# An adapter, a router and eight experts on one core: order of loads, constants, copies and weight pieces changed

### Which function is being tuned?

```python
# x: (8, 256, 256) f32; 8 batches; D = 256
x = hidden_states                                     # adapter, weights picked by language id of the batch
h = relu(x @ W1[lang] + b1[lang])                     # 256 -> 64
x = x + h @ W2[lang] + b2[lang]                       # 64 -> 256
xn = layernorm(x) * gamma[lang] + beta[lang]
logits = xn @ W_router + b_router                     # 8 experts, top 2, softmax over the two
for e in range(8):
    y = relu(xn @ W1[e] + b1[e]) @ W2[e] + b2[e]      # 256 -> 1024 -> 256
    out += y * w[:, e:e+1]
return x_in + out
```

### What was edited?

- The loads of experts 0 to 2 move back among the loads of rows and adapters: half an expert behind batches 2 and 3 each, expert 1 behind batch 5, the rest behind batch 7.
- TensorE and ScalarE no longer await all 14 constants before they start; each awaits what it needs, and the first two norm tables are issued before most of the constants are made.
- In the batch pipeline, two turns (j = 0 on ScalarE, j = 1 on TensorE) have another order.
- Behind the tables' products TensorE runs 12 idle products (`keep_warm`), and VectorE takes `norm_bound(0)` and the register loads of the first region at other places.
- In the tiles ScalarE copies the next tile's rows between the two `relu`s, and splits the high piece that it used to split one tile later.

```diff
@@ -245,6 +245,7 @@
...
         ident_ready = sem("ident_ready")
+        hid_one = sem("hid_one")
@@ -336,7 +337,6 @@
...
         PIECES_FIRST = PIECES
-        EARLY = 3
@@ -357,10 +357,9 @@
...
-            def load_expert(e):
-                for w in range(2):
-                    cols = slice(w * W1N, (w + 1) * W1N)
-                    sp.dma_start(raw[:, e, cols], w12[e, :, cols]).then_inc(raw_in[w][e], 16)
+            def load_weights(e, w):
+                cols = slice(w * W1N, (w + 1) * W1N)
+                sp.dma_start(raw[:, e, cols], w12[e, :, cols]).then_inc(raw_in[w][e], 16)
@@ -370,10 +369,11 @@
...
                     load_rows(b)
-                if b in (2, 4, 6):
-                    load_expert(b // 2 - 1)
-            for e in range(EARLY, E):
-                load_expert(e)
+                for e, w in {2: ((0, 0),), 3: ((0, 1),), 5: ((1, 0), (1, 1))}.get(b, ()):
+                    load_weights(e, w)
+            for e in range(2, E):
+                for w in range(2):
+                    load_weights(e, w)
@@ -382,7 +382,7 @@
...
-        CONSTS = 14
+        CONSTS = 13
@@ -392,33 +392,36 @@
...
                                pattern=[[-1, P]], channel_multiplier=1).then_inc(ident_ready, 1)
+            pool.memset(ones[:], 1.0).then_inc(consts, 1)
...
             pool.memset(before[:], 1.0).then_inc(const_step, 1)
-            pool.memset(ones[:], 1.0).then_inc(consts, 1)
+
+            def load_norms(b):
+                lang_id = pool.value_load(lang_sb[0:1, b:b + 1], min_val=0, max_val=L - 1)
+                pool.dma_start(cnorm[:, b], c_norm[bass.ds(lang_id, 1)].broadcast_to([P, 2 * D])).then_inc(norm_in[b], 16)
+
+            def store_rows(b):
+                pool.wait_ge(rows_low, b + 1)
+                pool.dma_start(xn_rows[:, b * TPB:(b + 1) * TPB], xs_words[:, b]).then_inc(xn_stored, 16)
+
+            pool.wait_ge(lang_in, 16)
+            for b in range(2):
+                load_norms(b)
...
             pool.memset(ones_h[:], 1.0).then_inc(consts, 1)
-            for to, pattern, base_of, step in ((rev[:], [[-1, E]], E, 0), (iota_lane[:], [[-1, P], [0, TG]], 0, 0),
-                                               (iota_tile[:], [[P, COLS], [0, TG]], 0, 0), (tok1[:], [[1, NT]], 1, NT),
+            for to, pattern, base_of, step in ((rev[:], [[-1, E]], E, 0), (tok1[:], [[1, NT]], 1, NT),
...
                           allow_small_or_imprecise_dtypes=True).then_inc(consts, 1)
-
-            def load_norms(b):
-                lang_id = pool.value_load(lang_sb[0:1, b:b + 1], min_val=0, max_val=L - 1)
-                pool.dma_start(cnorm[:, b], c_norm[bass.ds(lang_id, 1)].broadcast_to([P, 2 * D])).then_inc(norm_in[b], 16)
-
-            def store_rows(b):
-                pool.wait_ge(rows_low, b + 1)
-                pool.dma_start(xn_rows[:, b * TPB:(b + 1) * TPB], xs_words[:, b]).then_inc(xn_stored, 16)
-
-            pool.wait_ge(lang_in, 16)
-            for b in range(B):
+            for b in range(2, B):
                 load_norms(b)
+            for to, pattern in ((iota_lane[:], [[-1, P], [0, TG]]), (iota_tile[:], [[P, COLS], [0, TG]])):
+                pool.iota(to, pattern, base=0, channel_multiplier=0, allow_small_or_imprecise_dtypes=True).then_inc(consts, 1)
@@ -514,13 +517,16 @@
...
             act.dma_start(br_sb[:], b_router.broadcast_to([P, E])).then_inc(router_in, 16)
-            act.wait_ge(consts, CONSTS)
+            act.wait_ge(consts, 1)
...
             for j in range(FIRST_STAGE, LAST_STAGE):
-                stages(j, (norm_rows_t, 1), (square, 0), (deviation, 0), (adapter_hidden, -1), (rows_t, -2), (rows_hi, 1))
+                if j == 0:
+                    stages(j, (adapter_hidden, -1), (square, 0), (deviation, 0), (rows_t, -2))
+                else:
+                    stages(j, (norm_rows_t, 1), (square, 0), (deviation, 0), (adapter_hidden, -1), (rows_t, -2), (rows_hi, 1))
@@ -573,13 +579,14 @@
...
             rows_copy(2)
+            weights_high(PIECES_FIRST)
             for t in range(1, TILES):
-                for n in range(2):
-                    relu(t, n)
+                relu(t, 0)
...
                     rows_copy(t + 1)
-                if PIECES_FIRST + t - 1 < ALL_PIECES:
-                    weights_high(PIECES_FIRST + t - 1)
+                relu(t, 1)
+                if PIECES_FIRST + t < ALL_PIECES:
+                    weights_high(PIECES_FIRST + t)
@@ -644,12 +651,17 @@
...
             keep_warm(WARM_UP, 2)
-            pe.wait_ge(consts, CONSTS)
...
                     keep_warm(8, 2)
-                stages(j, (adapted, 0), (norm_rows_t, 1), (adapter_hidden, -1))
+                if j == 0:
+                    pe.wait_ge(hid_one, 1)
+                if j == 1:
+                    stages(j, (adapted, 0), (adapter_hidden, -1), (norm_rows_t, 1))
+                else:
+                    stages(j, (adapted, 0), (norm_rows_t, 1), (adapter_hidden, -1))
                 if j == -1:
+                    pe.wait_ge(consts, 2)
@@ -668,6 +680,7 @@
...
+            pe.wait_ge(consts, CONSTS)
@@ -687,6 +700,7 @@
...
             mm.then_inc(found_mm, 1)
+            keep_warm(12, 5)
@@ -876,7 +890,7 @@
...
-            dve.memset(hid[A:A + 1], 1.0).then_inc(consts, 1)
+            dve.memset(hid[A:A + 1], 1.0).then_inc(hid_one, 1)
@@ -916,7 +930,6 @@
...
             rows_lo(B - 1)
-            norm_bound(0)
@@ -971,10 +984,11 @@
...
             dve.tensor_copy(listed[:], ps_found).then_inc(listed_ready, 1)
+            norm_bound(0)
+            dve.wait_ge(listed_ready, 1)
+            regions = {0: (number(dve, RANK_LOW, 0), number(dve, RANK_HIGH, 0))}
...
                 norm_bound(g)
-            dve.wait_ge(listed_ready, 1)
-            regions = {0: (number(dve, RANK_LOW, 0), number(dve, RANK_HIGH, 0))}
...
             dve.wait_ge(scale_ready, 1)

```

More of the change, by code:

```diff
@@ L419, in _ @@
             pool.wait_ge(lang_in, 16)
-            for b in range(B):
+            for b in range(2):
                 load_norms(b)
+            pool.wait_ge(const_step, 3)
+            pool.affine_select(out=ident_h[:], in_=ident_h[:], compare_op=ALU.not_equal, fill=1.0, base=0,
+                               pattern=[[-1, P]], channel_multiplier=1).then_inc(consts, 1)
+            pool.affine_select(out=before[:], in_=before[:], compare_op=ALU.is_gt, fill=0.0, base=0,
+                               pattern=[[1, P]], channel_multiplier=-1).then_inc(consts, 1)
+            pool.memset(ones_h[:], 1.0).then_inc(consts, 1)
+            for to, pattern, base_of, step in ((rev[:], [[-1, E]], E, 0), (tok1[:], [[1, NT]], 1, NT),
+                                               (spare[:], [[0, 1]], DUMMY + 1, 1), (ids[:], [[1, E + 1]], 0, 0),
+                                               (tile_start[:], [[0, 1]], 0, P), (keys[:, 2:4], [[-1, 2]], 0, 1)):
+                pool.iota(to, pattern, base=base_of, channel_multiplier=step,
+                          allow_small_or_imprecise_dtypes=True).then_inc(consts, 1)
+            for b in range(2, B):
+                load_norms(b)
+            for to, pattern in ((iota_lane[:], [[-1, P], [0, TG]]), (iota_tile[:], [[P, COLS], [0, TG]])):
+                pool.iota(to, pattern, base=0, channel_multiplier=0, allow_small_or_imprecise_dtypes=True).then_inc(consts, 1)
             for b in range(B - 1):
```

### What does the profiler show before the change?

One profiled execution on the slowest core, in us unless ns is written; L12 is line 12 of the kernel. 1 busy time (PEld: TensorE's weight loads), 2 busy tenths in 40 slices (PEclk: granted clock), 3 DMA queues, 4 the chain that ended last, 5 costly groups with the idle time before them and its releaser, 6 DMA issues.

```text
span 317.2 us, 10101 instructions
## 1 busy us (share of the span) xinstructions
PE 284.6 (90%) x3513; PEld 253.8 (80%) x3514; DVE 214.0 (67%) x405; ACT 154.0 (49%) x269; POOL 165.7 (52%) x157
## 2 busy tenths in 40 slices
PE   6759999877898999999999999999999999999950
PEld 4436779866887988988989889989988999999940
DVE  0525887973987777877877777868777756565620
ACT  3436886003546456465564564654655544343310
POOL 8300112137007756666677677676765777566241
PEclk9977999969999999999999999999999999999995
DMA  6999999978102232232332322323323233333221
GB/s 170 331 400 407 415 428 420 423 290 315 22 2 52 39 52 50 39 51 48 45 53 37 51 50 34 51 51 40 60 36 51 53 49 56 52 48 42 29 32 18
DMA packets 15841, 38.82 MB, mean 122 GB/s; under 512 B 4034, under 2 KB 10306, under 8 KB 13602
## 3 DMA queue, kind: packets, MB, share of 16 engines
q0 software_dynamic: 10016, 14.59, 25.1%
q1 hardware_dynamic: 4946, 23.73, 18.9%
q10 hardware_dynamic: 848, 0.13, 0.2%
HBM read 31.16 MB, written 9.50 MB: 128 GB/s over the span
## 4 chain that ended last, share of the span: by engine, by line
PE 49%; DVE 13%; DMA 11%; issue 10%; ACT 6%; DVEq 4%; ACTq 3%; SPq 2%; POOL 2%; POOLq 0%
PE bank L749 22%; PE bank L765 16%; DMA out_rows<-row_region,scatter_idx 6%; DMA store<-in_x 4%; DVE row_region L1015 4%; ACT store L540 4%; ACTq L323 2%; PE bank L608 2%; PE bank L635 2%; DVEq L323 2%; PE bank L625 2%; PE bank L601 2%; DVE store L1003 2%; PE bank L729 1%; ACT xs_region L546 1%
## 5 line engine op out<-in xcount | busy, mean ns | idle before, releaser
L749 PE MATMUL bank<-xs_region,store 128*128 128x128 f16 x1872 | 111.2, 219 | 7.3 <-ACT xs_region L546 4.7
L749 PEld LDWEIGHTS bank<-xs_region,store 128*128 x1872 | 105.6, 98 | 13.6 <-issue 12.3
L765 PE MATMUL bank<-store 128*128 x936 | 108.6, 273 | 0.3 <-DVE store L1003 0.2
L765 PEld LDWEIGHTS bank<-store 128*128 128x128 f16 x936 | 89.6, 98 | 11.2 <-issue 0.9
L450 POOL DMA_INDIRECT out_rows<-row_region,scatter_idx x39 | 63.5, 1629 | 23.8 <-issue 14.9
L438 POOL DMA_INDIRECT xs_region<-xn_dram,gather_idx x39 | 38.6, 989 | 58.8 <-ACT row_region L561 55.6
L1015 DVE SCALAR_TENSOR_TENSOR row_region<-bank,undo_up,b1s_sb 128x512 f32<-128x512 f32 x78 | 55.8, 747 | 15.5 <-PE bank L749 13.8
L1003 DVE SCALAR_TENSOR_TENSOR store<-store,scale x32 | 41.4, 1294 | 35.3 <-ACT store L540 34.7
L553 ACT ACTIVATE store<-row_region 128x512 f16<-128x512 f32 x78 | 49.1, 630 | 26.7 <-DVE row_region L1015 25.7
L561 ACT ACTIVATE row_region<-row_region,xs_region 128x256 f32<-128x256 f32 x39 | 19.8, 508 | 78.7 <-DVE row_region L1028 78.7
L443 POOL DMA_INDIRECT xs_region<-gates_dram,gather_idx x39 | 48.4, 1241 | 11.9 <-issue 11.9
(11 more groups left out here) (136 smaller groups left out, 173.7 us busy)
## 6 DMA issues: line engine op xcount, KB each, us to landing
store<-in_w SPq DMA_DIRECT2D x16, 1024.0 KB, 20.1
store<-in_x SPq DMA_DIRECT2D x8, 256.0 KB, 13.8
cond_region<-in_c_norm POOLq DMA_DIRECT2D x8, 256.0 KB, 10.7
xn_dram<-xs_region POOLq DMA_DIRECT2D x8, 256.0 KB, 7.0
cond_region<-in_c_w SPq DMA_DIRECT2D x8, 192.5 KB, 12.8
cond_region<-in_b SPq DMA_DIRECT2D x1, 1024.0 KB, 17.5
xs_region<-xn_dram,gather_idx POOLq DMA_INDIRECT x39, 2.8
xs_region<-gates_dram,gather_idx POOLq DMA_INDIRECT x39, 2.9
```

Of the source, the lines that this page charges most:

```text
L749: mm = pe.matmul(ps_h[slot][n][:, c % (FC // 2)], weights(pair[w], w, column(c, k), P), xgt[:, slot, a, k], start=j == 0, stop=j == len(te ...
L765: mm = pe.matmul(ps_y[slot], ht[:, slot, a, c], weights(pair[w], w, W1N + c * D, D), start=c == 0 and a == HI and w == HIGH_AT, stop=c == ...
```

### How long did it take before?

| | |
|---|---|
| time, median of 3 runs | 327.21 us (319.04 to 331.44) |
| the profiled execution's own time | 319.11 us |
| its span | 317.2 us |
| TensorE matmul busy | 284.6 us (90%) |
| VectorE busy | 214.0 us (67%) |
| ScalarE busy | 154.0 us (49%) |
| GpSimd busy | 165.7 us (52%) |
| bytes moved | 38.82 MB, mean 122 GB/s |
| chain that ended last | PE 49%, DVE 13%, DMA 11%, issue 10%, ACT 6% |

### Did it help?

The kernel now needs 3.4% less time.

The changed kernel takes 308.85 us (median of 4 runs, 308.59 to 316.38) against 324.11 us before (319.04 to 331.44, also 4 runs now); the ratio, without the executions set apart below, is 0.9657, 95% interval 0.9593 to 0.9721. The span went from 317.2 us to 306.4 or 306.5 us in three executions, 10.7 to 10.8 us less, where the sum had 7; a fifth execution on record, outside the median, took 309.94 us with a span of 307.3.

The account below looks back on a forecast made before the run. A chain through batches, tables and weight products sets the first tile's start, then TensorE sets the pace. 2.5 - 0.6 + 1 + 4, about 7 us off 319.11, gives 312 us; likeliest median 316 us, range 309 to 325.

Parts of the forecast that it names:

- the fourth term: In the tiles: of TensorE's 4.7 us in eight gaps waiting for the next tile's row copy, about 4 us goes.
- First term: In the batches: the fourth batch's rows of x, queued behind expert 0, arrive about 2.5 us earlier.
- Second term: Behind the tables: 12 idle products cost 1.4 us, faster weight products return half of 1.6 us; a loss of 0.6 us.
- Third term: Before the scale's first step: VectorE's 1.66 us idle, mostly register loads that now run earlier, shrinks by about 1 us.
- The way to the slower side: Late expert loads (4 us) and relus delayed 0.2 us in 39 tiles give about 336 us; chance 0.05 for over 2% slower.

### Why was the prediction right and where it missed?

The direction was right, and so was the sign of each of the four terms; the size was not. 7 us were forecast off an execution of 319.1 us, and the span fell by 10.7 to 10.8 us (317.2 to 306.4 or 306.5).

**Main cause.** ScalarE makes each high piece of the weights one tile earlier, so VectorE no longer stands for it in the middle of a tile. That edit alone shortened the tiles from 225.2 to 218.3 us, 6.8 of the 7.5 us that the whole change takes off them. VectorE's wait for the high pieces fell from 33.9 to 8.1 us with it. The chain was high piece, low piece, bias, second relu, copy of the next tile's rows, next up products. Moving the copy ahead of the second relu, alone, took 3.6 us off, a part of the same delay. The rest of the gain is the front: with everything but the tile part the first tile came at 76.70 us instead of 80.37, 3.7 us earlier. The two add up to 11.2 us, 0.5 more than the span lost; each is read from one execution, and the old front came at 80.02 us in another.

**The failed step: the fourth term was mis-sized.** For the tiles the prediction took TensorE's row of waits, 4.7 us in eight gaps for the copy, as all that could go, and counted 4 us; it measured 7.5. It named the early high pieces, but priced only the copy, the last link of their chain. The row of waits counts from the end that the profile gives to the product before. Start to start, a step from down to the next up product takes 2.62 us in a tile without a wait, and the steps before the change ran 8.5 us over that in sum; one listed at 0.72 us had lost 0.88, and one with no listed wait had lost 0.19. The waits of the weight loads pointed to it: 9.8 us in 16 gaps before, 0.7 us after. The Trainium skill, page "Perfetto Trace Analysis", section "Tensor Engine Instruction (MATMUL, LD_WEIGHTS)", says that the profiler estimates the end of a TensorE instruction instead of observing it; the trace agrees, as the down products of a tile are drawn 2.78 us long where the next up product starts 2.62 us after them, and these 0.16 us are what the 0.72 lacks of 0.88.

**First term, the rows of the fourth batch: 2.5 us forecast, 3.0 to 4.0 measured.** With only the loads reordered TensorE took the rows up at 19.26 us; with the rest of the front changed as well, at 18.62, 18.83 and 19.48 us in three traces. With the old order it was 22.45 to 22.57 us in three traces and 24.37 in a fourth. So the loads did it, and an earlier start adds nothing that shows in this scatter. The estimate divided the moved 1,024 KB by 400 GB/s and no more. The experts' later loads did not come back as a wait: the weight products ran 64 in a row without one.

**Second term, the idle products: a loss of 0.6 us forecast, 1.3 to 1.5 measured.** The sign was right, the price was not: it was taken from 20 such products in 2.35 us at the full clock, 118 ns each. At this place 12 took 2.74 us, 228 ns each, as the granted clock was at its lower level, 0.50, while they ran (64.44 to 66.90 us with all but the tile part changed). What they gave back was forecast at half of 1.6 us and came to 1.2: the 64 products behind them took 4.71 us with them and 5.90 without. But they did not raise the clock: it was back at the full level at about 68.8 us in both executions, and with the idle products the weight products only began later in this low stretch. Over all traces the 64 took 4.71 and 5.32 us with idle products ahead of them and 5.26 to 6.53 us without, at most 1.8 us apart. With everything else as in the change, leaving the idle products out brought the first tile 1.5 us earlier.

**Third term, the register loads ahead of the bounds: 1 us forecast, 1.2 measured.** From TensorE's product that the scales are made of to the first tile it took 5.81 us before and 4.63 with the new front. The time is 5.95 us with only the loads reordered and 4.64 without the idle products, so neither of these made it; that it was the register loads is read from VectorE's idle time before the scale, 1.66 us before and 0.49 after, and no run moved them alone.

**The level.** The sum, taken from the profiled 319.1 us, gave 312 us; the forecast put the median at 316, between that and the 320 us from the median of 327.21 us. The time came out on the side of the profiled execution. With the measured terms, 7.5 us for the fourth, 3.7 for the first, 1.2 for the third and -1.4 for the second, the same sum gives 319.1 - 3.7 + 1.4 - 1.2 - 7.5 = 308.1 us, against 308.85 measured.

**The way to the slower side** named in the forecast, relus held back by the early high pieces and late weight loads, did not reach TensorE: VectorE now waits 2.9 us in nine places for a relu, but from up to up most tiles after the change take 5.52 us (2.90 to the down products and 2.62 from there), with no wait of TensorE listed in them. For the 48 up products of such a tile the Trainium skill, page "TensorE: Matmul & The Clock Gate", section "Wait — 56ns, not 53.3ns?", states 55.6 ns from start to start for 128 columns at the full clock, an estimate of 2.67 us; the trace agrees with 2.68 us. So in those tiles no gap is left to take.

### What carries over to other kernels?

Size a stall of a pipelined engine by the distance between starts in a turn without a wait and in one with it; the row of waits fell short here (4.7 us listed, 8.5 lost). Where three engines hand a piece on within one turn, try to move the first maker a turn ahead: here that removed the root (6.8 of 7.5 us), while moving only the last link removed a part (3.6). Price idle products at the clock of the place where they stand, and compare them with the work behind: 12 idle products cost 2.74 us here, and the 64 short ones behind them came out only 1.2 us shorter.

### What did the runs show of the hardware?

The same idle product of 256 columns cost 118 ns in one place of the kernel, at a granted clock of 1.00 (2.4 GHz), and 228 ns in another, at 0.50 (1.2 GHz), a factor of 1.9. The clock had fallen at about 62 us, while TensorE waited several times for the tables' vectors (5.97 of the 8 us from 56 to 64 us busy), and it rose at about 68.8 us whether the idle products ran there or not. Rows of x that queue behind expert weights came 3.0 to 4.0 us earlier for 1,024 KB moved away; at 400 GB/s these bytes take an estimated 2.6 us.
